# Gating the second pair of experts on GpSimd instead of VectorE in the third layer of a fused vision kernel

## The chip, the cores and the metric

The kernel runs on one core of a Trainium2 chip. The metric is the device time of one execution in microseconds (us); a kernel is run several times and the median is taken. The other evidence is a profile of one execution, whose span (first to last instruction) and whose own device time are both known.

## The reference, cut to what matters

Four layers follow each other on an image batch of shape (4, 32, 32, 64), 4096 tokens of 64 channels. Each layer has a mixing step and an expert step, both added to `x`. The change lies in the expert step of the third layer (`L2_ffn`): four small two-layer networks are computed for every token, and each output is weighted with a gate of the token, which is zero for two of the four. Behind it the fourth layer begins with a normalisation over the channels.

```python
topk_s, topk_i = jax.lax.top_k(scores, TOP_K)
w = jax.nn.softmax(topk_s, axis=-1)
out = jnp.zeros_like(x)
for ei in range(NUM_EXPERTS):
    g = jnp.where(topk_i == ei, w, 0.0).sum(-1)
    hh = jax.nn.gelu(x @ W1[ei] + b1[ei], approximate=False)
    out = out + g[..., None] * (hh @ W2[ei] + b2[ei])
return out
...
t = t + _L2_ffn_ref(_ln_t(t), ...)
x = _from_tokens(t, x)
x = x + _L3_conv_ref(_ln_c(x), L3_conv_h)
```

The scores come from a graph attention over 262144 edges, which the kernel computes in the stretch just ahead of the change.

## The kernel before, in words

The whole network is one program. The image sits in SBUF as `X`, 128 partitions by 32 tokens by 64 channels in float32; `XC`, `Y`, `SQ` and `ACC` are tiles of the same size that each stage uses anew. Every engine has its own instruction stream, written out in program order, one function for each: `sp` (SyncE, which issues the plain transfers), `v` (VectorE), `s` (ScalarE), `t` (TensorE), `q` (GpSimd). Streams meet at semaphores: `wait_ge` holds an engine until a count is reached, `then_inc` raises it when an instruction has finished. On VectorE `st(...)` (the class `Steps`) makes each step wait for the end of the one ahead.

While the edges are worked through, the four expert networks of the third layer are already computed, in units of two experts, and their ungated outputs are sent to HBM (`unit_out`). When the edge stage ends, these things follow:

- SyncE, in this order: it loads pieces 0 and 1 of the fourth layer's first-layer weights (L564, into `ACC` and `keys`; six pieces in all), the outputs of the first pair of experts (`pair0`, L569, into `hS`), those of the second pair (`pair1`, L571, two transfers into `Y` and `XC`, semaphore `pair_in[1]`), three masks and the second-layer weights `dn3`. Then it loads pieces 2 to 5, each once the piece two ahead of it has been cut, since they share two buffers.
- ScalarE: `cut_high(n)` (L1640) writes the upper half-precision part of a weight piece to the tile `up3` (which lies in `arena`), in its order between the gates' exponential and the layer normalisation.
- VectorE: it computes the gates (`top2_gates`, last step L703), then `cut_piece` for pieces 0 and 1 (L1350, the lower half-precision part), then gates and adds the first pair (`add_gated`, L1354 multiplies, L1355 adds, two of each with 2048 elements to the partition), then cuts pieces 2 and 3, then gates and adds the second pair, then goes on with `layer_norm` (L620 and on). The second pair stands in two halves of the tokens, `Y` and `XC`, each with both experts interleaved, so that it takes four multiplies and four adds of 1024 elements.
- GpSimd: after its last gather of the edge stage (L2195) it waits for `fetch_made` (the routing of the fourth layer's experts) and then gathers the tokens for them (L2218) and scatters the outputs (L2225).

The order of the work around the change is thus written by hand in the streams; no scheduler moves anything. The lines of VectorE in question:

```python
for n in range(2, 4):
    cut_piece(n)
v.wait_ge(pair_in[1], 32)
for h, ts in enumerate(HALVES):
    for k in range(2):
        add_gated(pair1[h][:, :, k], ts, 2 + k)
```

Of the kernel before, what the change touches and what calls it, by code (L numbers as in the profile page):

```python
# [28 lines left out]
ALU = mybir.AluOpType  # L29
# [4 lines left out]
P = 128  # L34
B, H, W, C = 4, 32, 32, 64
NT = W
GT = 4
NG = NT // GT
HALVES = (slice(0, NT // 2), slice(NT // 2, NT))
# [95 lines left out]
def settle(eng, sem):  # L135

    eng.sem_inc(sem, 1)


def build_program(nc, a, out):  # L140
    ctx = ExitStack()

    def sb(name, shape, dt=F32):
        return ctx.enter_context(nc.sbuf_tensor(name, shape, dt))

    def sem(name):
        return ctx.enter_context(nc.semaphore(name))

    with ctx:
        X = sb("X", [P, NT, C])  # L150
# [25 lines left out]
        gate = sb("gate", [P, NT, 8])  # L176
# [146 lines left out]
        pair1 = [z[:].rearrange("p t c -> p (t c)").rearrange("p (t k c) -> p t k c", t=NT // 2, k=2) for z in (Y, XC)]  # L323
# [121 lines left out]
        unit_sent = [sem(f"unit_sent{h}") for h in range(2)]  # L445
        pair_in = [sem(f"pair_in{h}") for h in range(2)]
        high_made = sem("high_made")
        places_out = sem("places_out")
        dst_stored = sem("dst_stored")
        row_in = [sem(f"row_in{h}") for h in range(ROWS)]  # L450
# [145 lines left out]
        def _(v):  # L596
            st = Steps(v, dve_step)
# [11 lines left out]
            def bc(ap, shape):  # L609
                return ap.to_broadcast(shape)  # L610
# [736 lines left out]
            def cut_piece(n):  # L1347
                at = slice(n * PIECE, (n + 1) * PIECE)
                v.wait_ge(high_made, n + 1)
                v.scalar_tensor_tensor(up3[:, 1, at], piece[n % 2], W_SCALE, up3[:, 0, at], ALU.mult, ALU.subtract).then_inc(piece_cut, 1)  # L1350

            def add_gated(part, ts, e):
                g = bc(gate[:, ts, e:e + 1], [P, ts.stop - ts.start, C])
                st(v.tensor_tensor(part, part, g, ALU.mult))  # L1354
                st(v.tensor_tensor(X[:, ts], X[:, ts], part, ALU.add))  # L1355

            for n in range(2):
                cut_piece(n)
            v.wait_ge(pair_in[0], 16)
# [1 line left out]
                add_gated(pair0[:, :, k], slice(0, NT), k)  # L1361
            for n in range(2, 4):
                cut_piece(n)
            v.wait_ge(pair_in[1], 32)
            for h, ts in enumerate(HALVES):
                for k in range(2):
                    add_gated(pair1[h][:, :, k], ts, 2 + k)


            layer_norm(X, 1e-6)  # L1370
# [731 lines left out]
        def _(q):  # L2102
# [96 lines left out]
            with q.If(unsorted > 0):  # L2199
                q.wait_ge(dst_stored, 16)  # L2200
                with q.Fori(0, NBLK // 2) as pair:
                    for half in range(2):
                        q.wait_ge(idx_ready, pair * 2 + half + 1)
                        settle(q, carried)
                        for c in range(BLK):
                            q.indirect_dma_start(gsrc[:, 0, c], None, src_rows,
                                                 bass.IndirectOffsetOnAxis(ap=ei[:, 0, 0, c:c + 1].bitcast(U32), axis=0)).then_inc(rest_src[half], 16)
                            q.indirect_dma_start(gdst[:, c], None, dst_rows,
                                                 bass.IndirectOffsetOnAxis(ap=ei[:, 0, 1, c:c + 1].bitcast(U32), axis=0)).then_inc(rest_dst[half], 16)
            q.wait_ge(fetch_made, 1)  # L2210
            q.wait_ge(stored, 16 * NG)

# [110 lines left out]
```

## Time and profile before

| what | value |
|---|---|
| device time, median of 3 runs | 1234.06 us (1233.39 to 1238.07) |
| device time of the profiled execution | 1230.44 us |
| its span | 1228.5 us |
| VectorE busy | 909.5 us (74%) |
| TensorE busy | 732.0 us (60%) |
| ScalarE busy | 424.7 us (35%) |
| GpSimd busy | 374.2 us (30%) |

The busy shares are means over many stages, and say little about the stretch of some 35 us that the change touches. That stretch is read from the timeline and from the chain of waits. "Idle before" in a row is the time in which the engine had nothing to run, and the name behind the arrow is what ended it. Queue rows (SPq, DVEq) are instructions that an engine's sequencer handles itself.

### The profile page before, as it was taken

Reading aid. Unit: us, or ns where it says so; the run is one execution under the profiler, and the core shown is the slowest. Engines: PE = TensorE matmul, PEld = TensorE weight load, DVE = VectorE, ACT = ScalarE, POOL = GpSimd, SP = SyncE. Lnnn points to the kernel's source line nnn. Section 1 sums busy time; section 2 is a strip of 40 time slices with the busy share of each in tenths; the row PEclk is TensorE's granted clock in tenths of the full one; section 3 lists DMA queues with packets and bytes.
Section 4 is the critical chain, followed back from the end, with each engine's and each line's share of the span. In section 5 each row is a group of like instructions: output and inputs, shape, how many; then the busy total and the mean of one; then the engine's idle time right before and its main releaser. Section 6 shows DMA issues by size and latency. Waiting matters only on the chain.

```text
span 1228.5 us, 16166 instructions
## 1 busy us (share of the span) xinstructions
PE 732.0 (60%) x4919; PEld 431.5 (35%) x4919; DVE 909.5 (74%) x1779; ACT 424.7 (35%) x780; POOL 374.2 (30%) x391
## 2 busy tenths in 40 slices
PE   0333589889443470048999887500122289999992
PEld 0133123223132140036666655300021256666661
DVE  3988888888768668979999888696898934444444
ACT  1413344444222221242666544012122034444440
POOL 4100300000200001027777777200000067777751
PEclk9755799999655675557999998855655589999996
DMA  8000000000000000011222221085001011111112
GB/s 209 1 0 1 1 1 1 1 1 1 0 1 0 1 1 32 4 29 28 64 75 62 61 45 18 5 267 130 0 0 35 1 22 25 26 25 26 26 22 109
DMA packets 25402, 41.61 MB, mean 34 GB/s; under 512 B 10219, under 2 KB 14443, under 8 KB 24299
## 3 DMA queue, kind: packets, MB, share of 16 engines
q1 hardware_dynamic: 12395, 29.12, 8.3%
q0 software_dynamic: 10624, 7.30, 4.2%
q10 hardware_dynamic: 2304, 4.20, 0.9%
q8 instruction: 43, 0.70, 0.2%
q14 instruction: 36, 0.29, 0.1%
HBM read 31.17 MB, written 9.42 MB: 33 GB/s over the span
## 4 chain that ended last, share of the span: by engine, by line
DVE 37%; PE 26%; POOL 16%; issue 14%; ACT 3%; DMA 3%; DVEq 1%; POOLq 0%; SPq 0%; ACTq 0%; PEldq 0%
POOL hS L2195 15%; PE ps L1778 9%; PE ps L1790 5%; DVE dn L729 3%; DVE seg L731 2%; DVE hS L776 2%; PE ps L1799 2%; DVE ACC L1406 2%; DVE lnvar L626 2%; DVE XC L623 2%; DVE lnsum L620 1%; DMA keys<-in_up 1%; PE ps L1959 1%; DVE hS L998 1%; PE ps L1871 1%
## 5 line engine op out<-in xcount | busy, mean ns | idle before, releaser
L2195 POOL DMA_INDIRECT hS<-src_rows,dn x176 | 181.3, 1030 | 58.7 <-issue 53.3
L2218 POOL DMA_INDIRECT hS<-x_rows,fetch x78 | 75.8, 972 | 230.0 <-DVE fetch L864 206.6
L1778 PE MATMUL ps<-xt,arena 128*128 128x256 f16 x936 | 129.9, 279 | 0.9 <-ACT xt L1514 0.7
L2042 PE MATMUL ps<-arena 128*128 128x320 f32 x352 | 109.7, 469 | 27.5 <-DVE arena L1250 27.5
L920 DVE SCALAR_TENSOR_TENSOR hS<-ps,sil 128x512 f32<-128x512 f32 x117 | 77.2, 685 | 59.6 <-ACT sil L1520 59.6
L1520 ACT ACTIVATE sil<-ps 128x512 f32<-128x512 f32 x117 | 69.9, 597 | 120.8 <-PE ps L1778 120.8
L1483 ACT ACTIVATE hS<-ps,ub 128x512 f32<-128x512 f32 x128 | 80.2, 683 | 55.0 <-PE ps L1831 54.9
L1778 PEld LDWEIGHTS ps<-xt,arena 128*128 x936 | 87.0, 98 | 32.9 <-issue 17.7
L2225 POOL DMA_INDIRECT y_rows<-hS,fetch x78 | 77.0, 988 | 47.3 <-DVE hS L927 35.1
L2042 PEld LDWEIGHTS ps<-arena 128*128 128x128 f32 x352 | 70.5, 205 | 59.1 <-issue 34.3
L1668 PE MATMUL ps<-identh,yg 128*128 128x128 f16 x160 | 22.5, 291 | 108.2 <-DVE yg L669 92.2
L1850 PE MATMUL ps<-hS,dn 128*64 128x512 f32 x256 | 69.9, 625 | 23.9 <-DVE hS L776 23.9
L776 DVE TENSOR_TENSOR hS<-hS,ps 128x1024 f32<-128x1024 f32 x64 | 78.1, 1221 | 6.1 <-PE ps L1842 2.6
L1790 PE MATMUL ps<-hS,farhi 128*64 128x256 f32 x468 | 76.1, 404 | 0.0
L1831 PE MATMUL ps<-yT,up 128*128 128x512 f16 x256 | 67.4, 387 | 0.0
L1250 DVE TENSOR_TENSOR arena<-hS 128x1280 f32<-128x1280 f32 x44 | 63.8, 1490 | 0.7
L1442 ACT ACTIVATE SQ<-XC 128x1024 f32<-128x1024 f32 x18 | 19.0, 1056 | 129.7 <-DVE XC L623 129.0
L2180 POOL MEMSET hS<- 128x8704 bf16 x1 | 7.4, 7351 | 183.6 <-DVEq L1034 183.6
L913 DVE COPY farhi<-dn 128x384 f32 x39 | 14.2, 363 | 63.4 <-PE ps L1790 60.6
L1454 ACT ACTIVATE yT<-ps 128x512 f16<-128x512 f16 x48 | 29.2, 609 | 76.3 <-PE ps L1668 76.3
L1668 PEld LDWEIGHTS ps<-identh,yg 128*128 128x128 f16 x160 | 13.9, 124 | 115.2 <-issue 114.0
L1594 ACT ACTIVATE XC<-iotaP,dn 128x128 f32<-128x128 f32 x176 | 53.6, 389 | 0.5 <-ACT sil L1618 0.4
(438 smaller groups left out, 1527.7 us busy)
## 6 DMA issues: line engine op xcount, KB each, us to landing
arena<-place_rows SPq DMA_DIRECT2D x22, 256.0 KB, 3.4
unit_out<-sil ACTq DMA_DIRECT2D x16, 256.0 KB
hS<-src_rows,dn POOLq DMA_INDIRECT x176, 2.9
ACC<-in_up SPq DMA_DIRECT2D x6, 457.5 KB, 6.3
keys<-in_up SPq DMA_DIRECT2D x6, 457.5 KB, 8.3
hS<-unit_out SPq DMA_DIRECT2D x1, 2048.0 KB, 13.1
dn<-in_dn SPq DMA_DIRECT2D x1, 1536.0 KB, 21.6
hS<-x_rows,fetch POOLq DMA_INDIRECT x78, 2.4
```

The costliest lines, as they stand in the source:

```text
L776: v.tensor_tensor(hidden[:, at:at + 2], hidden[:, at:at + 2], bc(ps[6 + u % 2][:, :].unsqueeze(1), [P, 2, GN]), ALU.mult).then_inc(hid_gat ...
L920: v.scalar_tensor_tensor(hid3[:, n % HID], ps[2 + n % 2][:, :], UNSCALE, sil[:, n % 2, :], ALU.mult, ALU.mult).then_inc(two_made, 1)
L1483: s.activation(hidden[0:KH, c % (2 * SLOTS)], ps[c % 4][0:KH, :], ACT.Gelu, bias=ub[m][0:KH, 2 * q + k:2 * q + k + 1], scale=UNSCALE).then ...
L1520: s.activation(sil[:, n % 2], ps[n % 2][:, :], ACT.Silu, scale=UNSCALE).then_inc(two_silu, 1)
L1778: ins = t.matmul(ps[2 * w + n % 2][:, c * SLOT:(c + 1) * SLOT], up3[:, part, bass.ds(expert[0] * PER_E + (w * UP3H + at), P)], xt3[:, i % ...
L1790: ins = t.matmul(ps[4 + i % 2][c * C:(c + 1) * C, 0:SLOT], dnw[:, i % 2, 2 * q + c], hid3[:, n % HID, c * SLOT:(c + 1) * SLOT], start=(q = ...
L1831: ins = t.matmul(ps[c % 4][0:KH, :], up[m][:, part, at:at + KH], yT[:, g * GN:(g + 1) * GN], start=(part == 0), stop=(part == 1))
L1850: ins = t.matmul(ps[4][k * C:(k + 1) * C, :], dn[m][:, 2 * q + k, :], hidden[0:KH, (2 * n + k) % (2 * SLOTS)], start=(q == 0), stop=(q == ...
L2042: ins = t.matmul(ps[6 + b % BANDS][:, 0:BAND * MSG], onehot[:, b % 2, c], spread[:, b % 2, c].rearrange("p w m -> p (w m)"), start=False, ...
L2195: q.indirect_dma_start(gsrc[:, b % GATHERS, c], None, src_rows, bass.IndirectOffsetOnAxis(ap=nodes[:, at:at + 1].bitcast(U32), axis=0)).th ...
L2218: q.indirect_dma_start(got3[:, i % AHEAD, j], None, x_rows, bass.IndirectOffsetOnAxis(ap=fetch[:, 0, at:at + 1].bitcast(U32), axis=0)).the ...
L2225: q.indirect_dma_start(y_rows, bass.IndirectOffsetOnAxis(ap=fetch[:, 1, at:at + 1].bitcast(U32), axis=0), rows3[:, i % AHEAD, j], None).th ...
```

## The change

VectorE no longer multiplies the second pair by its gates. It raises a new semaphore, `gates_made`, when the gates are there, and ahead of its adds it waits for another, `pair_gated`, in the place of `pair_in[1]`. GpSimd, between the edge gathers and the token gathers, waits for the gates and for the second pair, and multiplies it in two operations: one for the 16 tokens in `Y`, one for those in `XC`, each over both experts (2048 elements to the partition). The four adds stay on VectorE. Line numbers behind the first insertion grow by 2 and more.

```diff
@@ -445,6 +445,8 @@
         pair_in = [sem(f"pair_in{h}") for h in range(2)]
         high_made = sem("high_made")
+        pair_gated = sem("pair_gated")
+        gates_made = sem("gates_made")
         places_out = sem("places_out")
@@ -1354,6 +1356,7 @@
                 st(v.tensor_tensor(part, part, g, ALU.mult))
                 st(v.tensor_tensor(X[:, ts], X[:, ts], part, ALU.add))
 
+            v.sem_inc(gates_made, 1)
             for n in range(2):
                 cut_piece(n)
             v.wait_ge(pair_in[0], 16)
@@ -1361,10 +1364,10 @@
                 add_gated(pair0[:, :, k], slice(0, NT), k)
             for n in range(2, 4):
                 cut_piece(n)
-            v.wait_ge(pair_in[1], 32)
+            v.wait_ge(pair_gated, 2)
             for h, ts in enumerate(HALVES):
                 for k in range(2):
-                    add_gated(pair1[h][:, :, k], ts, 2 + k)
+                    st(v.tensor_tensor(X[:, ts], X[:, ts], pair1[h][:, :, k], ALU.add))
@@ -2207,6 +2210,11 @@
+            q.wait_ge(gates_made, 1)
+            q.wait_ge(pair_in[1], 32)
+            for h, ts in enumerate(HALVES):
+                q.tensor_tensor(pair1[h], pair1[h], gate[:, ts, 2:4].unsqueeze(3).to_broadcast([P, NT // 2, 2, C]), ALU.mult).then_inc(pair_gated, 1)
+
             q.wait_ge(fetch_made, 1)
             q.wait_ge(stored, 16 * NG)
```

VectorE's order, from the cut of piece 2 to the layer normalisation, is this before (`arena` holds `up3`, `hS` holds `pair0`):

```order
L1350 SCALAR_TENSOR_TENSOR arena<-ACC,arena 128x1830 [waits high_made,dve_step]
L1350 SCALAR_TENSOR_TENSOR arena<-keys,arena 128x1830 [waits high_made]
L1354 TENSOR_TENSOR Y<-Y,gate 128x16x64 [waits pair_in1]
L1355 TENSOR_TENSOR X<-X,Y 128x1024 [waits dve_step]
L1354 TENSOR_TENSOR Y<-Y,gate 128x16x64 [waits dve_step]
L1355 TENSOR_TENSOR X<-X,Y 128x1024 [waits dve_step]
L1354 TENSOR_TENSOR XC<-XC,gate 128x16x64 [waits dve_step]
L1355 TENSOR_TENSOR X<-X,XC 128x1024 [waits dve_step]
L1354 TENSOR_TENSOR XC<-XC,gate 128x16x64 [waits dve_step]
L1355 TENSOR_TENSOR X<-X,XC 128x1024 [waits dve_step]
L620 TENSOR_REDUCE lnsum<-X 128x32 [waits dve_step]
```

and this with the change:

```order
L1352 SCALAR_TENSOR_TENSOR arena<-ACC,arena 128x1830 [waits high_made,dve_step]
L1352 SCALAR_TENSOR_TENSOR arena<-keys,arena 128x1830 [waits high_made]
L1370 TENSOR_TENSOR X<-X,Y 128x1024 [waits pair_gated]
L1370 TENSOR_TENSOR X<-X,Y 128x1024 [waits dve_step]
L1370 TENSOR_TENSOR X<-X,XC 128x1024 [waits dve_step] x2
L622 TENSOR_REDUCE lnsum<-X 128x32 [waits dve_step]
```

The four multiplies (L1354) are gone, and the first add waits for GpSimd instead of the transfers.

GpSimd's order, from the end of the edge stage's conditional block to the first token gathers, with the change (before, the two gather rows stand right behind the branch):

```order
L2202 UNCONDITIONAL_BRANCH
L2216 ISA
L2216 TENSOR_TENSOR Y<-Y,gate 128x2048 [waits pair_in1,gates_made]
L2216 TENSOR_TENSOR XC<-XC,gate 128x2048
L2226 DMA hS<-x_rows,fetch 128x128 [waits stored,fetch_made]
L2226 DMA hS<-x_rows,fetch 128x128 x7
```

Three rows are new: the two multiplies, and ahead of them an ISA row that carries no wait, such as also stands ahead of the kernel's other changes of kind of operation on GpSimd (from elementwise work to the reduction over all partitions and back).

## Rows read from the trace of the kernel before

**Rows 1.** The page: span, busy time of each engine, GpSimd's slices.
```profile
span 1228.5 us, 16166 instructions
PE 732.0 (60%) x4919; PEld 431.5 (35%) x4919; DVE 909.5 (74%) x1779; ACT 424.7 (35%) x780; POOL 374.2 (30%) x391
...
POOL 4100300000200001027777777200000067777751
```

**Rows 2.** Chain that ended last, 838 to 856 us: start, length, what.
```profile
821.43 18.02 DMA keys<-in_up
...
841.22 2.06 DVE arena L1350
...
852.01 1.24 DVE X L1355
```

**Rows 3.** Timeline of VectorE, 816 to 862 us: start, length, line, operation.
```profile
816.53 0.29 DVE L703 TENSOR_TENSOR gate<-gate,gsum 128x128 f32<-128x128 f32 x1
...
823.13 2.29 DVE L1355 TENSOR_TENSOR X<-X,hS 128x2048 f32<-128x2048 f32 x1
...
827.78 2.29 DVE L1355 TENSOR_TENSOR X<-X,hS 128x2048 f32<-128x2048 f32 x1
837.25 2.06 DVE L1350 SCALAR_TENSOR_TENSOR arena<-ACC,arena 128x1830 f16<-128x1830 f32 x1 [7.17 <-ACT arena L1640]
...
843.21 1.22 DVE L1354 TENSOR_TENSOR Y<-Y,gate 128x1024 f32<-128x1024 f32 x1
...
853.27 2.29 DVE L620 TENSOR_REDUCE lnsum<-X 128x32 f32<-128x2048 f32 x1
855.60 0.18 DVE L621 TENSOR_SCALAR lnneg<-lnsum 128x32 f32<-128x32 f32 x1
```

**Rows 4.** Second pair's later transfer: issue, size, us to landing; then VectorE's semaphore instructions.
```profile
807.69 0.43 SPq L571 DMA_DIRECT2D XC<-unit_out  x1
...
XC<-unit_out SPq DMA_DIRECT2D x1, 1024.0 KB, 17.0
...
L1349 DVEq EVENT_SEMAPHORE  x3: 21/21/21, 816.5 to 870.2; - x3
```

**Rows 5.** A group on GpSimd by shape: count, busy us, mean ns, idle before.
```profile
L2159 POOL TENSOR_SCALAR sil<-sil 128x256 f32<-128x256 f32 x1 | 0.9, 899 | 0.1
```

**Rows 6.** Timeline of VectorE and GpSimd where both work, 131 to 134 and 474 to 480 us.
```profile
131.35 2.92 POOL L2159 TENSOR_SCALAR arena<-arena 128x1024 f32<-128x1024 f32 x1 [94.47 <-DVEq L1032]
...
132.72 0.42 DVE L763 TENSOR_TENSOR gatep<-gate,gatep 128x256 f16<-128x256 f32 x1
...
474.78 4.50 POOL L2184 TENSOR_TENSOR X<-X,bet 128x2048 f32<-128x2048 f32 x1 [7.58 <-DVEq L1124]
477.10 2.22 DVE L621 TENSOR_SCALAR lnneg<-lnsum 128x32 f32<-128x32 f32 x1
```

**Rows 7.** Timeline of GpSimd (one row of VectorE): changes of kind, gathers, the long wait.
```profile
12.89 0.28 POOL L2112 TENSOR_SCALAR_AFFINE_SELECT ident<-ident 128x128 f32<-128x128 f32 x1 [11.45 <-issue]
...
536.77 0.38 DVE L1159 TENSOR_REDUCE small<-hS 128x4 f32<-128x128 f32 x1
537.28 0.39 POOL L2187 PARTITION_ALL_REDUCE small<-small  x1 [58.00 <-DVE small L1159]
543.00 1.30 POOL L2195 DMA_INDIRECT hS<-src_rows,dn  x1 [5.32 <-DMA src_rows<-hS]
...
776.71 0.95 POOL L2195 DMA_INDIRECT hS<-src_rows,dn  x1 [0.30 <-issue]
984.22 0.98 POOL L2218 DMA_INDIRECT hS<-x_rows,fetch  x1 [206.57 <-DVE fetch L864]
```

**Rows 8.** Stretches: length, busy us (count) of PE, PEld, DVE, ACT, POOL, PEclk, DMA share, GB/s.
```profile
843.20:849.50 6.30, 0.00 (x0) 0.00 (x0) 6.13 (x7) 0.00 (x0) 0.00 (x0) 0.50 0.91 199
849.50:861.00 11.50, 0.00 (x0) 0.00 (x0) 11.10 (x10) 3.52 (x4) 0.00 (x0) 0.50 0.00 0
...
861.01 1.71 ACT L1640 ACTIVATE arena<-ACC 128x1830 f16<-128x1830 f32 x1
```

## The prediction, made before the changed kernel was run

> **What bounds the kernel here.** The page comes first: VectorE is the busiest engine with 909.5 us of a span of 1228.5, and GpSimd is busy for 30% [rows 1]. In the slices GpSimd stands at 0 between the edge stage and the token gathers; its last edge gather starts at 776.71 and the next thing it does starts at 984.22, after a wait of 206.57 us [rows 7]. So the engine that takes the work is free. That is no gain yet: what counts is whether the multiplies that leave VectorE are on the path that sets the end.
>
> The chain of waits answers that [rows 2]. The load of weight piece 3 into `keys` takes 18.02 us from 821.43, ScalarE cuts its upper part, VectorE from 841.22 its lower part (2.06 us), and then come, without a break, the four multiplies and four adds of the second pair, up to 853.25; L620 starts the layer normalisation at 853.27 [rows 3]. All eight steps lie on the chain, since the transfers they need have long landed.
>
> The timeline also shows room: between the last add of the first pair (ends 830.07) and the cut of piece 2 at 837.25, VectorE idles for 7.17 us, waiting for ScalarE and that for a load [rows 3].
>
> **The change, part by part.**
>
> *Removed:* four multiplies of 1024 elements, the first of them 1.22 us [rows 3]. The eight steps of one size run from 843.21 to 853.27, 10.06 us; the four adds alone take half, 5.03 us. They are on the path, so **5.03 us** go.
>
> *Added on VectorE:* one semaphore increment, 0.02 us by the nearest rows of its queue [rows 4], ahead of the cuts of pieces 0 and 1. Those cuts release the loads of pieces 2 and 3, so it is on the path: 0.02 to 0.03 us lost. The wait for `pair_gated` takes the place of the one for `pair_in[1]`, one for one.
>
> *Added on GpSimd:* two multiplies of 2048 elements. The gates are ready at 816.82 [rows 3]. The later half of the second pair is issued at 807.69 and lands 17.0 us later, at 824.7 [rows 4]. So GpSimd starts at 824.7. The nearest row is L2184, a two-input float32 operation of the same size with a broadcast second input: 4.50 us [rows 6], and I take it. From below I see no reason for less; from above the dearest elementwise row is 0.899 us for 256 elements, 3.51 ns each, or 7.2 us for 2048 [rows 5]. With 4.50 and a gap of 0.1, GpSimd ends at 833.8; with 7.2 it ends at 839.2. VectorE asks for the result at 843.2, so the cover is 9.4 us by the one and 4.0 us by the other. Behind the two multiplies on GpSimd only the token gathers wait, and they are due 150 us later [rows 7].
>
> *The ISA row on GpSimd* carries no wait, so it is passed soon after 777 and has 47 us until 824.7. Nothing of its cost shows where one stood ahead of the reduction at 537.28: that starts 0.13 us after the end (537.15) of the VectorE step it waited for [rows 7]. The highest price of such a change that the trace could hide is the 11.45 us ahead of L2112 [rows 7]. I take 0, as the room is four times the bound.
>
> *Both engines at once.* GpSimd will multiply while VectorE works on the first pair, whose operations each read two SBUF operands. Two rows bound what that costs. L763, two SBUF inputs, ran beside a GpSimd operation that lasted from 131.35 to 134.27 and took its 0.42 us like everywhere else: cost 0. L621, a tensor-scalar step of 0.18 us elsewhere [rows 3], took 2.22 us and ended when GpSimd's 4.50 us ended: it was held to the end of the other's operation [rows 6]. L763 is nearer, being of the kind of the steps here, and I take little or nothing; but the other end must be worked out. If each operation holds the other engine back for its full length from 825.42 on, two GpSimd operations (9.0 us) and two of VectorE (4.6 us) end at 839.1. The cut of piece 2 then runs from 839.1 to 841.2, not from 837.25. Piece 3 could not be cut before 841.22 anyway [rows 2], so even this costs nothing: the 7.17 us of idle time take it. What it eats is the margin, and from there on each further us on GpSimd is a us lost.
>
> The Trainium skill speaks against the change at this point: "SBUF — State Buffer", section "Who interferes with whom", says that a VectorE instruction with two SBUF inputs contends with a GpSimd instruction that reads SBUF, and that the later one is blocked until the first has ended. By that rule the sum is the case just worked out, again 5.0 us, with no margin left; L763's 0.42 us beside a running GpSimd operation doesn't agree with it.
>
> *Downstream.* What could hold the 5.0 us back later is work tied to a transfer and not to VectorE: pieces 4 and 5. Their loads are over by 849.5 (DMA share 0.91 before, 0.00 from there to 861), and ScalarE takes piece 4 at 861.01, in its order behind the normalisation [rows 8]. Moved up by 5 us that is 856.0, still 6 us after the landing, or 4 us if piece 2 is cut 1.9 us later. Nothing else on the way to the token gathers is a load that started earlier; I expect the rest of the program to shift as a whole.
>
> *Sum:* 5.03 − 0.03 = 5.0 us. The profiled execution took 1230.44 us (span 1228.5 and 1.9 around it), so it would take 1225.4. The median of the three runs shown is 1234.06, 3.6 us above the profiled one; the same 5.0 us taken off it gives **1229.1 us**, a ratio of 0.996. About 0.5% (6.2 us) is what a measurement of this kernel can tell from no change, so the likeliest outcome counts as the same.
>
> **The rivals.**
>
> *Taking turns, and a dearer multiply.* Both engines hold each other back fully, and the multiply with a gate for every 64 elements costs more than 4.50. From 4.5 on, each us per operation moves the adds by 2 us. At 5.75 us (halfway between 4.5 and 7.0) 2.5 us of the gain are left: 1231.6. At 7.0 us nothing is, and at the bound of 7.2 it is 0.3 us slower, 1234.4. For it: L621's 2.22 us. Against it: L763, and L2184's 4.50 for the same number of elements, also with a broadcast operand.
>
> *The change of code falls behind the wait.* If the ISA row's work begins only when the multiply is released, GpSimd starts at 824.7 + 11.45 = 836.2 and ends at 845.3; the adds end at 850.3, a gain of 3.0 us: 1231.1. For it: L2112's 11.45 us. Against it: the reduction at 537.28, which started at once.
>
> *The first token gather pays* (slower). In the kernel before, every gather runs behind the reduction over partitions, and the token gathers come with nothing in between [rows 7]. Now two elementwise operations and an ISA row stand between. If the gather's code has to come back, it does so when `fetch` is made, on the path to all token work: up to 11.45 us. It decides from 5.0 us on; at the bound it gives 1234.06 − 5.0 + 11.45 = 1240.5. Against it: no ISA row stands ahead of the gathers, and the first gather after a change of code, at 543.00, took 1.30 us against 0.95 and 0.98 later, 0.3 us more [rows 7].
>
> That the change does not do what it says I exclude: the multiplies are gone from VectorE's order.
>
> **How the numbers follow.** The forecast (4.5 to 5.0 us saved) gets 0.78, the turns with a dearer multiply 0.12, the late change of code 0.05, the gather that pays 0.05. The three runs shown lie 4.7 us apart, half of which is 2.3. The range goes from the fastest run less 5.0 and less 2.3, 1226.1, to the 2.5 us gain of the first rival, 1231.6, plus 2.3, 1233.9: 1226 to 1234. Faster by over 0.5% needs 1.2 us more than the sum, well within that scatter: 0.22 of the forecast's 0.78. The rest of it, 0.56, with 0.12 and 0.05 of the first two rivals is 0.73 for no difference. Slower is the gather's 0.05.
>
> **What would show it.** Right: two GpSimd operations of about 4.5 us from about 824.7; four adds back to back from 843.2, L622 at 848.2; the first token gather at 979.2 with some 0.98 us. Wrong: a VectorE wait for GpSimd ahead of the adds, first-pair operations stretched beyond 839, the ISA row's time between 824.7 and the first multiply, or more than 0.5 us between `fetch` and the first gather.

## The result: 13.9 us faster, where 5.0 were forecast

The changed kernel takes 1219.88 us (1217.80 to 1221.30), the kernel before 1233.74 us (1232.74 to 1238.92) in the same comparison: a ratio of 0.988, interval [0.985, 0.990]. The forecast was 1229.1 us with a range from 1226 to 1234. The time lies below that range, and the gain is 2.8 times the one worked out.

The profiled execution after the change took 1217.8 us, with a span of 1215.8. Its page answers to [rows 1]:

```profile
span 1215.8 us, 16167 instructions
...
PE 730.3 (60%) x4919; PEld 430.8 (35%) x4919; DVE 911.9 (75%) x1775; ACT 425.0 (35%) x780; POOL 403.8 (33%) x393
...
POOL 5600300000200001037777777211000067777751
```

VectorE has four instructions fewer but is busy 2.4 us longer, and GpSimd, which was given two operations of 3.6 to 4.5 us, is busy 29.6 us longer: both hints that operations were stretched. The span is 12.7 us shorter. Where that comes from is read by cutting both executions at the same three places: the first step of VectorE's first convolution group (L662, after the change L664), the end of the gates (L703, L705), and the normalisation behind the second pair (L620, L622). The columns are the stretch and its length, then the busy time (count) of PE, PEld, DVE, ACT and POOL, the granted clock, the DMA share and GB/s. Before:

```profile
0.00:28.43 28.43, 0.00 (x0) 0.00 (x0) 7.93 (x8) 4.91 (x5) 13.53 (x37) 1.00 0.91 224
28.43:816.53 788.10, 487.73 (x3015) 276.26 (x3015) 651.46 (x1339) 300.65 (x546) 207.83 (x198) 0.78 0.09 21
816.53:853.27 36.74, 0.00 (x0) 0.00 (x0) 27.25 (x17) 3.61 (x3) 0.00 (x0) 0.50 0.83 249
853.27:1228.50 375.23, 244.23 (x1904) 155.25 (x1904) 222.91 (x416) 115.51 (x227) 152.84 (x156) 0.80 0.10 26
```

After:

```profile
0.00:19.47 19.47, 0.00 (x0) 0.00 (x0) 7.87 (x9) 4.91 (x5) 15.52 (x37) 1.00 0.89 265
19.47:807.77 788.30, 485.42 (x3015) 275.38 (x3015) 651.78 (x1339) 301.01 (x546) 225.03 (x198) 0.78 0.11 22
807.77:839.92 32.15, 0.00 (x0) 0.00 (x0) 28.98 (x13) 3.58 (x3) 9.84 (x2) 0.50 0.94 279
839.92:1215.80 375.88, 244.86 (x1904) 155.39 (x1904) 223.25 (x416) 115.51 (x227) 153.36 (x156) 0.80 0.11 26
```

The stretch that was forecast, third of the four, is 4.59 us shorter. The middle is 0.20 longer and the tail 0.65. The rest, 8.96 us, was won in the first stretch, 788 us **ahead** of the change. 8.96 − 0.20 + 4.59 − 0.65 = 12.70. The 0.20 and the 0.65 say little: over the eleven profiles of this document, cut at the same places, the middle is between 785.3 and 792.8 us long and the tail between 375.2 and 376.5.

**The first stretch.** Its chain of waits in the kernel before, start and length, which the prediction had not read:

```profile
1.24 0.21 POOL ones L2111
1.50 0.15 issue
1.70 11.19 issue
12.89 0.29 POOL ident L2112
```

GpSimd's pause ahead of its first elementwise operation is on the path: this is the same 11.45 us that the prediction used as a bound for something else [rows 7]. What VectorE's timeline of before says at the other end of it:

```profile
28.43 0.42 DVE L662 SCALAR_TENSOR_TENSOR ygf<-XC,rstd 128x256 f32<-128x256 f32 x1 [14.22 <-POOLq L2168]
```

VectorE stood idle for 14.22 us because GpSimd's constants and cut weights were late. The same two steps after the change (timeline of GpSimd, then of VectorE):

```profile
1.94 0.29 POOL L2115 TENSOR_SCALAR_AFFINE_SELECT ident<-ident 128x128 f32<-128x128 f32 x1 [0.50 <-POOL ones L2114]
```

```profile
19.47 0.43 DVE L664 SCALAR_TENSOR_TENSOR ygf<-XC,rstd 128x256 f32<-128x256 f32 x1 [5.03 <-POOLq L2171]
```

The pause is 0.50 us, GpSimd starts 10.95 us sooner and VectorE 8.96 us sooner. The 2.0 us between the two are GpSimd's busy time in that stretch, 15.52 against 13.53.

**The stretch of the change.** Timeline of both engines after the change; it answers to [rows 3]:

```profile
807.77 0.29 DVE L705 TENSOR_TENSOR gate<-gate,gsum 128x128 f32<-128x128 f32 x1
808.21 2.07 DVE L1352 SCALAR_TENSOR_TENSOR arena<-ACC,arena 128x1830 f16<-128x1830 f32 x1
...
816.08 4.20 POOL L2216 TENSOR_TENSOR Y<-Y,gate 128x2048 f32<-128x2048 f32 x1 [46.88 <-DMA XC<-unit_out]
816.81 5.61 DVE L1356 TENSOR_TENSOR hS<-hS,gate 128x2048 f32<-128x2048 f32 x1
820.24 5.68 POOL L2216 TENSOR_TENSOR XC<-XC,gate 128x2048 f32<-128x2048 f32 x1
822.45 5.61 DVE L1357 TENSOR_TENSOR X<-X,hS 128x2048 f32<-128x2048 f32 x1
...
828.95 2.06 DVE L1352 SCALAR_TENSOR_TENSOR arena<-ACC,arena 128x1830 f16<-128x1830 f32 x1 [0.89 <-ACT arena L1643]
...
832.91 2.07 DVE L1352 SCALAR_TENSOR_TENSOR arena<-keys,arena 128x1830 f16<-128x1830 f32 x1 [1.89 <-ACT arena L1643]
834.89 2.48 DVE L1370 TENSOR_TENSOR X<-X,Y 128x1024 f32<-128x1024 f32 x2
...
837.40 2.48 DVE L1370 TENSOR_TENSOR X<-X,XC 128x1024 f32<-128x1024 f32 x2
839.92 2.29 DVE L622 TENSOR_REDUCE lnsum<-X 128x32 f32<-128x2048 f32 x1
```

Two things are to be seen. The engines take turns: each row from 816.81 to 828.06 ends 2.14 us (VectorE) or 3.50 us (GpSimd) after the end of the other engine's row ahead of it, so 5.61 and 5.68 are waits plus work. And it costs nothing: the cut of piece 2 at 828.95 still waits 0.89 us for ScalarE and its load, where it waited 7.17 [rows 3]. The four adds then run back to back as forecast. The chain agrees, the load of piece 3 still ends it:

```profile
812.78 18.34 DMA keys<-in_up
...
838.66 1.24 DVE X L1370
839.92 2.30 DVE lnsum L622
```

### The profile page after: what moved, and what is told of

Its sections match the earlier page's. It is cut to its first block, busy times and chain, and to the rows that moved or that the text cites. A ratio compares the mean times of both kernels' runs of the same rounds, so it can differ in the third digit from the quotient of the medians.

```text
span 1215.8 us, 16167 instructions
## 1 busy us (share of the span) xinstructions
PE 730.3 (60%) x4919; PEld 430.8 (35%) x4919; DVE 911.9 (75%) x1775; ACT 425.0 (35%) x780; POOL 403.8 (33%) x393
## 4 chain that ended last, share of the span: by engine, by line
DVE 37%; PE 26%; POOL 16%; issue 13%; ACT 3%; DMA 3%; DVEq 1%; POOLq 0%; SPq 0%; ACTq 0%; PEldq 0%
POOL hS L2198 15%; PE ps L1781 10%; PE ps L1793 5%; DVE dn L731 3%; DVE seg L733 2%; DVE hS L778 2%; PE ps L1802 2%; DVE ACC L1409 2%; DVE lnvar L628 2%; DVE XC L625 2%; DVE lnsum L622 2%; DMA keys<-in_up 2%; PE ps L1962 1%; DVE hS L1000 1%; PE ps L1671 1%
## 5 line engine op out<-in xcount | busy, mean ns | idle before, releaser
L2045 PE MATMUL ps<-arena 128*128 128x320 f32 x352 | 107.2, 461 | 30.3 <-DVE arena L1252 30.3
L778 DVE TENSOR_TENSOR hS<-hS,ps 128x1024 f32<-128x1024 f32 x64 | 78.2, 1221 | 6.8 <-PE ps L1845 3.3
```

The source lines that it names most:

```text
L778: v.tensor_tensor(hidden[:, at:at + 2], hidden[:, at:at + 2], bc(ps[6 + u % 2][:, :].unsqueeze(1), [P, 2, GN]), ALU.mult).then_inc(hid_gat ...
L2045: ins = t.matmul(ps[6 + b % BANDS][:, 0:BAND * MSG], onehot[:, b % 2, c], spread[:, b % 2, c].rearrange("p w m -> p (w m)"), start=False, ...
```

## The experiments

**Theory.** On GpSimd each change between elementwise work and the reduction over partitions loads other code (the ISA rows). One such row stands ahead of the first elementwise operation at the start of the program, and none of the edits in e1 to e4 touches it. What is loaded when an execution ends is still there when the next begins. Before, the program's last change was to the reduction, so every execution began with a load, for which GpSimd stood still for 11.45 us and VectorE later waited. The two new multiplies change the code back 400 us ahead of the end, hidden in a wait, and the start has nothing to load. **Rivals.** (a) The text matters, not what is run: a longer GpSimd program, or an ISA row more in it, shifts where instructions lie, and the start is quicker for that. (b) The start's gain has nothing to do with GpSimd's late rows, and the 8.96 us are a matter of the edits on VectorE. Four kernels tell these apart.

**e1_reload_only**: the kernel before, with one tiny elementwise operation on GpSimd (a column of a constant that is not used again) in the wait ahead of the token gathers. All multiplies stay on VectorE.

```diff
+            q.tensor_tensor(bet1[:, 0:1], bet1[:, 0:1], gam1[:, 0:1], ALU.mult)
             q.wait_ge(fetch_made, 1)
```

> The kernel before, with one tiny elementwise multiply of one column (a tile that is no longer used) on GpSimd between the edge gathers and the token gathers, so that GpSimd ends on the elementwise code; VectorE keeps its four multiplies. Theory (what GpSimd had loaded last stays over to the next execution, so the first change of code at the program's start has nothing to load): the 11.45 us ahead of the affine select near the start shrinks to about 0.5 us, VectorE's first group starts at about 19.5 instead of 28.4, and the time is 9.0 us lower: about 1224.8. Rival (the whole gain of 13.9 us hangs on the multiplies moved away): 1233.7, with the pause at the start.

Measured: 1222.45 us, ratio 0.991 [0.988, 0.994] to the kernel before (1232.04 in that comparison). Its timeline, GpSimd and VectorE:

```profile
1.94 0.29 POOL L2112 TENSOR_SCALAR_AFFINE_SELECT ident<-ident 128x128 f32<-128x128 f32 x1 [0.50 <-POOL ones L2111]
...
19.36 0.42 DVE L662 SCALAR_TENSOR_TENSOR ygf<-XC,rstd 128x256 f32<-128x256 f32 x1 [5.01 <-POOLq L2168]
...
779.67 0.48 POOL L2210 TENSOR_TENSOR bet<-bet,gam 128x1 f32<-128x1 f32 x1 [7.61 <-issue]
```

One operation of a single column to the partition takes the pause away, and 9.6 us go with it, most of what the change gained. Rival (b) falls. The operation itself, in the last row, begins 7.61 us after the gather ahead of it: the change from the reduction's code to the elementwise code is paid here instead, in a wait where it costs nothing.

**e2_reload_undone**: the changed kernel, with a reduction over partitions behind the two multiplies, so that GpSimd ends on that code again. (Its output, `counts`, is not read again.)

```diff
+            q.partition_all_reduce(counts[:, 0:5], over[:, 0:5], P, RMAX)
             q.wait_ge(fetch_made, 1)
```

> The changed kernel, with one more reduction over all partitions (small, its result unused) on GpSimd behind the two multiplies, so that GpSimd ends on the reduction's code. Theory (left-over code decides the pause at the start): the pause of some 11 us ahead of the affine select is back, and of the change only the stretch from the gates to the normalisation is left: 9.0 us more than the changed kernel, about 1228.9. Rival (the gain hangs on the multiplies alone): as the changed kernel, 1219.9.

Measured: 1226.38 us, ratio 0.994 [0.992, 0.997]. Timeline:

```profile
13.72 0.28 POOL L2115 TENSOR_SCALAR_AFFINE_SELECT ident<-ident 128x128 f32<-128x128 f32 x1 [12.29 <-issue]
...
29.27 0.43 DVE L664 SCALAR_TENSOR_TENSOR ygf<-XC,rstd 128x256 f32<-128x256 f32 x1 [15.03 <-POOLq L2171]
...
841.07 0.39 POOL L2218 PARTITION_ALL_REDUCE counts<-over  x1 [6.29 <-issue]
...
848.31 2.29 DVE L622 TENSOR_REDUCE lnsum<-X 128x32 f32<-128x2048 f32 x1
```

The pause is back, and what is left is the forecast's own gain: from the gates (816.64 here) to the normalisation it is 31.67 us against 36.74, 5.07 less. The row at 841.07 shows the pause of a change the other way, from elementwise code to the reduction's: 6.29 us. The two parts make up the whole as far as the intervals can tell: 0.9907 × 0.9944 = 0.985, beside 0.988 [0.985, 0.990] for the change.

**e3_reload_never_run**: e1's operation, but inside the conditional block of the edge stage, which these inputs never enter: the operation and its ISA row are in the program, and aren't run.

```diff
             with q.If(unsorted > 0):
...
+                q.tensor_tensor(bet1[:, 0:1], bet1[:, 0:1], gam1[:, 0:1], ALU.mult)
                 q.wait_ge(dst_stored, 16)
```

> The kernel before, with the tiny elementwise multiply and the change of code ahead of it inside the conditional block of the edge stage that these inputs never enter. Theory (what was executed last stays loaded): nothing is executed, the pause stays, 1233.7. Rival (what stands in the program text decides, for example what is loaded ahead when the program is set up): the pause is gone, about 1224.8.

**e4_longer_stream**: three reductions more (into `counts`) at the place of e1's operation: the stream is longer, more of it is run, and the code at the end is the same as before.

```diff
+            for k in range(3):
+                q.partition_all_reduce(counts[:, k:k + 1], over[:, k:k + 1], P, RMAX)
             q.wait_ge(fetch_made, 1)
```

> The kernel before, with three more small reductions over all partitions (results unused) on GpSimd at the place where the change puts its three rows, so that its stream grows by three rows but keeps the reduction's code loaded. Theory (left-over code): the pause at the start stays, 1233.7 to 1234.5. Rival (the length or place of GpSimd's instruction stream decides how it starts): the pause moves or goes, down to 1224.8.

Measured: 1230.83 us, ratio 0.999 [0.998, 1.001], and 1231.80 us, ratio 1.000 [0.998, 1.002]. The first elementwise operation of e3, then that of e4 with e4's added reductions:

```profile
13.18 0.28 POOL L2112 TENSOR_SCALAR_AFFINE_SELECT ident<-ident 128x128 f32<-128x128 f32 x1 [11.74 <-issue]
```

```profile
13.90 0.28 POOL L2112 TENSOR_SCALAR_AFFINE_SELECT ident<-ident 128x128 f32<-128x128 f32 x1 [12.46 <-issue]
...
779.70 0.97 POOL L2211 PARTITION_ALL_REDUCE counts<-over  x3
```

The three reductions start 0.05 us after the gather ahead of them, where e1's operation waited 7.61 us: without a change of kind there is no pause. Rival (a) falls: only an elementwise operation that is run, with its ISA row, behind the last reduction takes the pause away. The operation and its ISA row were not run apart.

**e9_loads_held**: why the change to elementwise code takes 11.45 to 12.46 us at the start and 7.61 in the middle (e1). e2, with SyncE's first load held until GpSimd has done four constants. Its one run took 1224.61 us; the whole program begins later by the edit, so only the pause is read.

```diff
+            sp.wait_ge(pool_const, 4)
```

> The changed kernel with the extra reduction at its end (so that the pause at the start is back, 12.29 us there), and SyncE holds back every load until GpSimd's first affine select is done. The whole program starts later by that, so its total time says nothing; only the pause is looked at. Theory (the load of GpSimd's code shares the DMA engines with the first loads, which makes it longer at the start than the 6.29 us it took in the middle of the program): the affine select starts at about 8 instead of 13.7. Rival (the code for elementwise work is simply longer to load than that of the reduction, or the first load of an execution costs more): it stays at 13 to 14.

```profile
8.58 0.28 POOL L2116 TENSOR_SCALAR_AFFINE_SELECT ident<-ident 128x128 f32<-128x128 f32 x1 [7.14 <-issue]
...
838.85 0.39 POOL L2219 PARTITION_ALL_REDUCE counts<-over  x1 [6.01 <-issue]
```

With those loads out of the way the same pause is 7.14 us instead of 12.29, near the 7.61 of e1: some 5 us of it come with the loads that run beside it. By what the loads lengthen it is not shown; the DMA share is 0.91 in the pause of the kernel before, 0.06 in that of e1 and 0.00 here. The changes to the reduction's code, 6.29 and 6.01 us, ran beside weight loads for part of their time and were not lengthened in that way. The Trainium skill, "GPSIMD Engine Reference", section "2.1 Instruction dispatch", says that the first call of freshly loaded code pays about 6 us for the load. The 6.01 to 7.61 us agree roughly, and the start's pause is twice that.

The other disputed point is whether the turns cost anything, and what the margin was.

**e5_gpsimd_later**: the changed kernel with `gates_made` raised behind the gating of the first pair, so that GpSimd multiplies while VectorE waits for piece 2.

```diff
-            v.sem_inc(gates_made, 1)
             for n in range(2):
                 cut_piece(n)
...
                 add_gated(pair0[:, :, k], slice(0, NT), k)
+            v.sem_inc(gates_made, 1)
```

> The changed kernel, but GpSimd is told that the gates are there only when VectorE has added the first pair, so that its multiplies no longer run beside VectorE's first-pair operations. Theory (the two engines hold each other back, but the idle time ahead of the cut of piece 2 takes it): the two stretched first-pair operations fall from 5.61 to 2.29 us each, GpSimd's two to about 4.1 to 4.5 us each, ending near 831 on the changed kernel's scale, the cut of piece 3 starts within 0.3 us of where it did, and the time is that of the changed kernel, 1219.9 (1218 to 1222). Rival (the turns cost time): up to 6.6 us less, 1213.

Measured: 1220.64 us, ratio 0.989 [0.986, 0.992], beside 1232.33 for the kernel before: the same time as the change. Timeline:

```profile
821.08 2.29 DVE L1356 TENSOR_TENSOR hS<-hS,gate 128x2048 f32<-128x2048 f32 x1
...
825.85 3.64 POOL L2216 TENSOR_TENSOR Y<-Y,gate 128x2048 f32<-128x2048 f32 x1 [51.95 <-DVEq L1364]
829.45 3.64 POOL L2216 TENSOR_TENSOR XC<-XC,gate 128x2048 f32<-128x2048 f32 x1
...
833.14 2.06 DVE L1352 SCALAR_TENSOR_TENSOR arena<-ACC,arena 128x1830 f16<-128x1830 f32 x1 [7.44 <-ACT arena L1643]
```

Undisturbed, VectorE takes 2.29 us as before and GpSimd 3.64, and the wait ahead of the cut is 7.44 us, against 7.17 in the kernel before. So the turns were real and free, and the multiply is cheaper than the 4.50 us that the prediction took and held for the lower end.

**e8_third_multiply**: the changed kernel with a third GpSimd multiply of the same size on `SQ`, which nobody reads at that time, ahead of the two, to use up the margin.

```diff
             q.wait_ge(pair_in[1], 32)
+            q.tensor_tensor(SQ[:], SQ[:], gate[:, :, 2:3].to_broadcast([P, NT, C]), ALU.mult)
```

> The changed kernel, with a third GpSimd multiply of 2048 elements (on a tile whose content is no longer used) ahead of the two. Theory (the turns have eaten most of the idle time, so that GpSimd has about 1 to 3 us left before it delays the cuts): the chain of GpSimd and first-pair operations ends 4.1 to 5.7 us later, at 832 to 834 on the changed kernel's scale instead of 828.06, piece 2 is cut late, piece 3 too, and the adds start 1.3 to 3.2 us later: 1221 to 1223. Rival (nothing is held back, GpSimd has the 9.4 us of cover of the sum): as the changed kernel, 1219.9, with the first-pair operations at 2.29 us.

Measured: 1218.64 us, ratio 0.988 [0.985, 0.991]: no loss that can be told. The timeline shows why the expectation missed:

```profile
828.43 4.95 DVE L1352 SCALAR_TENSOR_TENSOR arena<-ACC,arena 128x1830 f16<-128x1830 f32 x1 [0.47 <-ACT arena L1643]
...
833.30 2.05 DVE L1352 SCALAR_TENSOR_TENSOR arena<-keys,arena 128x1830 f16<-128x1830 f32 x1
835.27 2.47 DVE L1370 TENSOR_TENSOR X<-X,Y 128x1024 f32<-128x1024 f32 x2
```

The cut of piece 2 is held and takes 4.95 us, but the cut of piece 3 behind it had 1.89 us of idle time of its own, which takes most of that. From the gates to the adds it is 27.65 us against 27.12 in the changed kernel, 0.53 more. The expectation (1221 to 1223 us) had priced the third multiply at 4.1 to 5.7 us and overlooked that second slack.

Two kernels use what was learned. **e6_adds_in_the_gaps**: VectorE takes an add of the second pair while it waits for piece 2, and two while it waits for piece 3 (`add_second(h, k)` is the changed kernel's add of half `h`, expert `k`).

```diff
-            for n in range(2, 4):
-                cut_piece(n)
             v.wait_ge(pair_gated, 2)
-            for h, ts in enumerate(HALVES):
-                for k in range(2):
-                    st(v.tensor_tensor(X[:, ts], X[:, ts], pair1[h][:, :, k], ALU.add))
+            add_second(0, 0)
+            cut_piece(2)
+            add_second(0, 1)
+            add_second(1, 0)
+            cut_piece(3)
+            add_second(1, 1)
```

> The changed kernel, with one add of the second pair ahead of the cut of piece 2 and two between the cuts of pieces 2 and 3, where VectorE idles for 0.89 and 1.89 us; the fourth add stays behind the cuts. Theory (those idle times are the only slack left in the stretch): 2.7 us less than the changed kernel, about 1217.2, and the normalisation starts 2.7 us sooner after the gates. Rival (moving the cut of piece 2 by 0.4 us delays later loads on the path): no gain, 1219.9.

Measured: 1214.75 us, ratio 0.985 [0.982, 0.989]. From the gates (807.28) to the normalisation it is 29.31 us, 2.84 less than in the changed kernel, where 2.7 were expected. The median is further below the changed kernel's, but the two were measured in different comparisons, and as ratios they differ by 0.2%, some 2.7 us.

```profile
827.61 1.23 DVE L1367 TENSOR_TENSOR X<-X,Y 128x1024 f32<-128x1024 f32 x1
...
836.59 2.29 DVE L622 TENSOR_REDUCE lnsum<-X 128x32 f32<-128x2048 f32 x1
```

**e7_first_weights_sooner**: e6, and GpSimd cuts the first convolution's weights ahead of 14 constants that are needed later; VectorE waits for those constants only where it first uses them. That aims at the 5.03 us that VectorE still idles at the start.

```diff
-            v.wait_ge(pool_const, POOL_CONSTS)
+            v.wait_ge(pool_const, FIRST_CONSTS)
...
-            t.wait_ge(pool_const, POOL_CONSTS)
+            t.wait_ge(pool_const, FIRST_CONSTS)
...
+            q.wait_ge(w0_in, 80)
+            cut(w0in, stage_w0)
+            q.sem_inc(weights_cut, 1)
...
-            q.wait_ge(w0_in, 80)
-            cut(w0in, stage_w0)
-            q.sem_inc(weights_cut, 1)
```

> The kernel with the adds in the gaps, and at the start GpSimd cuts the first layer's weights ahead of 14 constants that are only needed later; VectorE and TensorE wait for the first 16 constants there and VectorE for all of them ahead of the first experts. Theory (without the pause GpSimd's constants still end the first wait: 5.03 us of VectorE's idle time there ended by GpSimd): the first group starts 4.4 us sooner, near 15.0, and the time is 4 to 5 us below that of the kernel with the adds in the gaps, about 1212.8. Rival (something else, the first layer's loads, sets the start): no further gain, 1217.2.

Measured: 1211.58 us (1210.34 to 1211.91), ratio 0.982 [0.979, 0.985], the fastest of all, and 3.2 us below e6, where 4 to 5 were expected. The first group starts 4.09 us sooner than in the changed kernel, and its wait is 1.10 us:

```profile
15.38 0.42 DVE L665 SCALAR_TENSOR_TENSOR ygf<-XC,rstd 128x256 f32<-128x256 f32 x1 [1.10 <-POOLq L2160]
```

## Why the prediction was wrong, step by step

*The ISA row on GpSimd.* This is the step that failed: "I take 0, as the room is four times the bound." For its own place that was right: GpSimd's first multiply began at 816.08, as soon as the second pair had landed. But the row, with the operations behind it, also decides whether the next execution begins with the pause: −8.96 us in the profile, −9.6 us in e1 by the medians. The prediction had the 11.45 us before its eyes [rows 7] and used them only as a bound for the new row. It read the chain of waits only around the change. Read from its start, that chain shows the pause on the path, and the question what makes it, and whether GpSimd's new last instructions bear on it, would have followed.

*The rest shifts as a whole.* For what lies behind, nearly so: the tail grew by 0.65 us, which lies within what the eleven profiles show (375.2 to 376.5). That nothing ahead of the gates would move was never said but lay in the sum, and it was wrong by the 9 us.

*The multiplies removed.* 5.03 us forecast, net 5.0; the stretch shows 4.59 in the changed kernel and 5.07 in e2. The adds run back to back in both. What differs is mainly the load of piece 3, 18.34 us in the changed kernel and 17.86 in e2, against 18.02 before [rows 2].

*The semaphore increment.* Taken as 0.02 to 0.03 us. From the start of the last gate step to the start of the first cut it is 0.44 us (807.77 to 808.21) against 0.32 in the kernel before and 0.33 in e5, where the increment stands elsewhere: 0.11 us. The step was right that it is on the path, and too small by a factor of four.

*The price of the multiply.* 4.50 us taken, with "no reason for less" from below. It is 3.64. The range of this cost was closed on the wrong side.

*Both engines at once.* The preferred reading, "little or nothing" from L763, was wrong; the other end, worked out from L621 [rows 6], is what happened: first-pair operations of 5.61 us and turns throughout. The Trainium skill, "SBUF — State Buffer", section "Who interferes with whom", says the same (the later of the two is blocked until the first has ended), and the trace agrees with 2.14 and 3.50 us of work behind each wait. That this costs nothing was also worked out, and holds: the 7.17 us of idle time shrank to 0.89. Why L763 ran undisturbed beside its GpSimd operation stays open; that operation read one tensor, the multiplies two. The number of tensors alone is not the answer, as GpSimd's scaling of one tensor was held behind a VectorE step near the start (the third point of the last section).

*The rivals and the chances.* The turns of the first rival came, and its dearer multiply fell with 3.64 us. The late change of code fell with the start at 816.08. The slower rival, that the first token gather pays, fell too:

```profile
970.99 1.19 POOL L2226 DMA_INDIRECT hS<-x_rows,fetch  x1 [145.07 <-DVE fetch L866]
```

It starts 0.30 us after the end of `fetch`, and is 0.21 us longer than the 0.98 before [rows 7]. The same 1.19 us stand in e1 and in e2, which ends on the reduction's code again, and 0.98 in e3 and e4, so this much does come with a change of code, but not for code that has to come back. That a change of code could also *save* a load, at another place than where it stands, was not among the rivals, so no part of the range was held for it. A gain above 0.5% had a chance of 0.22, but as scatter around the 5.0 us; that the gain came out above 0.5% is no merit of that reasoning.

**What stays open.** That the code is left over from the execution ahead is inferred: four kernels show that a row run late in the program decides how an execution begins. An execution behind another program, or the first after loading, was not tried; there the gain may be absent. The middle stretch, at which no edit aims, is 785.3 to 789.1 us in the profiles with the pause and 787.9 to 792.8 in those without (790.97 in e1), so a part of the start's gain may be lost there; what moves it was not looked for.

## What to carry to other kernels

Read the chain of waits from the first microsecond, not only around the change: a pause at the start put down to "issue" is a cost like any other. When a kernel runs again and again, its end is the neighbour of its start: ask what state each engine is left in, and put the change back where a long wait hides it (here one operation on one column was worth 9 us). When two engines take turns, the cost is decided by the idle time behind them, so count each wait on the path and not only the first.

## What was unexpected of the hardware

- GpSimd's first elementwise operation waited 11.45 to 12.46 us when GpSimd's last change of code in the program was to the reduction's, and 0.50 us when it was to elementwise code.
- The change to elementwise code took 7.61 us in the middle of the program (e1), 7.14 at the start with the first loads held (e9), and 12.29 there with them (e2). The change to the reduction's code took 6.01 to 6.29 us.
- Small operations on GpSimd suffer most from turns. With the start moved up they meet VectorE's long steps: a scaling of 16 columns takes 2.30 us instead of 0.43, and ends 0.12 us after the VectorE step beside it. GpSimd's busy time in the middle stretch is 225.03 us against 207.83, while that stretch as a whole is only 0.20 us longer.
- A GpSimd multiply of 2048 elements to the partition by a gate repeated over 64 of them takes 3.64 us, where a like operation with another repeated operand took 4.50 [rows 6].
